# Cross-attention and routed experts: scores ahead of transpositions in the first and last pass, and high parts first in the last pair's output products

### What does this kernel compute?

```python
# x: 64 x 128 x 256, ctx: 64 x 128 x 192; 16 heads of 64; 8 experts, the best 2 for each token
def attention(x, context, w_q, w_k, w_v, w_o, b_o):
    q, k, v = (heads of x @ w_q, context @ w_k, context @ w_v)
    attn = softmax(einsum('bhid,bhjd->bhij', q, k) * 64 ** -0.5)
    out = einsum('bhij,bhjd->bhid', attn, v)
    return out.reshape(B, Sq, 1024) @ w_o + b_o

def experts(x, gate, W1, b1, W2, b2):
    raw_gate = softmax(x @ gate)                     # 8 experts
    gate_topk = best 2 of raw_gate, made to sum to 1
    h = relu(x @ W1[e] + b1[e]);  y = h @ W2[e] + b2[e]
    return sum over e of gate_topk[e] * y

x = x + attention(layernorm(x), ctx, ...)
x = x + experts(layernorm(x), ...)
```

### What does the change do?

In the passes of pair 0 and pair 31 each slot issues the scores ahead of the transpositions. In the two output products of the last pair, the 16 matmuls that need only the high part of the values' result come first and wait for ScalarE's copy, and the 8 that need the low part follow, with the wait for VectorE's subtraction ahead of them.

```diff
                     elif kind == "o":
 
-                        wait(pe, v_lo, it, "w2" if k == 0 else "w3")
+                        halves_of = "w2" if k == 0 else "w3"
+                        if isinstance(it, int) and it == PAIRS:
+
+                            wait(pe, v_hi, it - 1 if k == 0 else it, halves_of)
+                            for c in range(CHUNKS):
+                                for r in (1, 0):
+                                    pe.matmul(dst[:, 0:WIDE], ot[0][:, k, c, :], wo[r][:, c, :],
+                                              start=c == 0 and r == 1, stop=False)
+                            wait(pe, v_lo, it, halves_of)
+                            for c in range(CHUNKS):
+                                last = pe.matmul(dst[:, 0:WIDE], ot[1][:, k, c, :], wo[0][:, c, :],
+                                                 start=False, stop=c == CHUNKS - 1)
+                            last.then_inc(a_full.sem, 1)
+                            return
+                        wait(pe, v_lo, it, halves_of)
...
                         late, of = LATE[n]
+
+                        ahead = isinstance(it, int) and it in (0, PAIRS - 1)
+                        if has(it, CUR) and ahead:
+                            scores(it, n)
                         if has(it, of):
                             transposes(it, late, (n - 2) % 8)
-                        if has(it, CUR):
+                        if has(it, CUR) and not ahead:
                             scores(it, n)
```

### What did one profiled run look like?

The page is one execution under the profiler, slowest core; times in us unless marked ns, Lnnn a source line. Parts: engine busy times, 40 slices in busy tenths (PEclk is TensorE's granted clock), DMA queues, the critical chain, the costliest instruction groups (busy, mean ns, idle before and its releaser), DMA issues.

```text
span 1655.6 us, 44861 instructions
## 1 busy us (share of the span) xinstructions
PE 1619.5 (98%) x13844; PEld 1540.7 (93%) x13845; DVE 1267.8 (77%) x3309; ACT 1188.3 (72%) x3485; POOL 808.9 (49%) x920
## 2 busy tenths in 40 slices
PE   6999999999999999999999999999799999999997
PEld 6899999999999999999999999999799999999997
DVE  6677888777788877777887777778678777777775
ACT  5777777777777777777777777777566777777674
POOL 4244454454444445444444544444436555555555
PEclk9999999999999999999999999999999999999999
DMA  8032111112211111221111122111489855555554
GB/s 266 16 90 71 57 57 57 57 65 93 71 57 57 57 57 64 87 78 58 57 57 57 64 80 83 61 57 45 148 240 260 180 88 89 82 89 88 84 85 63
DMA packets 106299, 144.01 MB, mean 87 GB/s; under 512 B 12752, under 2 KB 88656, under 8 KB 106128
## 3 DMA queue, kind: packets, MB, share of 16 engines
q1 hardware_dynamic: 60800, 87.95, 16.4%
q0 software_dynamic: 26816, 37.32, 12.8%
q10 hardware_dynamic: 18640, 18.19, 4.1%
HBM read 76.05 MB, written 67.38 MB: 87 GB/s over the span
## 4 chain that ended last, share of the span: by engine, by line
PE 70%; issue 7%; DVE 7%; DMA 5%; DVEq 3%; POOL 2%; ACT 2%; POOLq 1%; ACTq 1%; SPq 0%
PE bank_a L1362 33%; PE bank_s L1362 11%; PE bank_t L1369 8%; PE bank_v L1395 8%; DMA out<-stage_room,number 5%; DVE hid L1290 3%; DVE stage_room L1307 3%; PE bank_a L1427 2%; PE bank_a L1428 2%; PE bank_a L1435 2%; PE bank_a L1436 2%; PE bank_a L1459 2%; DVEq L1302 1%; POOL out L713 1%; DVEq L1281 1%
## 5 line engine op out<-in xcount | busy, mean ns | idle before, releaser
L642 POOL TENSOR_TENSOR prob<-prob,inv 128x512 f32<-128x512 f32 x256 | 271.1, 1059 | 600.6 <-DVE inv L937 597.5
L755 ACT ACTIVATE prob<-bank_s,low 128x128 f32<-128x128 f32 x1024 | 361.7, 367 | 189.5 <-DVE low L932 186.1
L932 DVE TENSOR_REDUCE low<-bank_s 128x4 f32<-128x512 f32 x256 | 176.3, 689 | 208.9 <-PE bank_s L1362 206.4
L713 POOL DMA_INDIRECT out<-stage_room,number x142 | 230.8, 1625 | 53.8 <-issue 53.2
L755 ACT ACTIVATION_READ_ACCUMULATOR prob<-bank_s,low 128x1 f32 x1024 | 210.7, 206 | 0.0
L866 ACT ACTIVATE hidt_h<-hid 128x512 fp32r<-128x512 f32 x142 | 89.7, 632 | 125.7 <-DVE hid L1290 123.8
L959 DVE TENSOR_TENSOR kt_l<-bank_a,kt_h 64x512 fp32r<-64x512 f32 x256 | 173.3, 677 | 3.1 <-ACT kt_h L772 1.2
L1369 PE MATMUL bank_t<-ident,prob 128*128 128x128 f32 x1024 | 161.0, 280 | 9.6 <-POOL prob L642 9.5
L1362 PE MATMUL bank_s<-kt_l,qt_h 128*128 128x256 f32 x512 | 165.3, 323 | 0.0
L748 ACT ACTIVATE probt<-bank_t 128x512 f32<-128x512 f32 x256 | 152.8, 597 | 8.6 <-issue 6.2
L772 ACT ACTIVATE kt_h<-bank_a 64x512 fp32r<-64x512 f32 x256 | 151.5, 592 | 4.9 <-PE bank_a L1362 3.4
(11 more groups left out here) (227 smaller groups left out, 5291.8 us busy)
## 6 DMA issues: line engine op xcount, KB each, us to landing
stage_room<-lists ACTq DMA_DIRECT2D x67, 265.0 KB
halves<-stage_room SPq DMA_DIRECT2D x32, 512.0 KB
homes<-halves SPq DMA_DIRECT2D x16, 1024.0 KB, 5.6
xin<-in_x SPq DMA_DIRECT2D x32, 256.0 KB, 2.7
stage_room<-in_x SPq DMA_DIRECT2D x32, 256.0 KB
stage_room<-in_w SPq DMA_DIRECT2D x32, 256.0 KB, 4.1
out<-stage_room SPq DMA_DIRECT2D x32, 256.0 KB, 2.2
cin<-in_ctx SPq DMA_DIRECT2D x32, 128.0 KB, 2.4
```

What stands on the lines that cost most here:

```text
L642: pool.tensor_tensor(prob[:, n % 4, :, :], prob[:, n % 4, :, :], wide(inv[:, n % 4, :], P), ALU.mult).then_inc(s_norm.sem, 1)
L713: pool.indirect_dma_start(out, bass.IndirectOffsetOnAxis(ap=number[:, u, b:b + 1], axis=0), ysum[:, u, b, :], None, compute_op=ALU.add).th ...
L755: e = act.activation(prob[:, n % 4, h, :], bank_s[n % 2][:, h * P:(h + 1) * P], ACT.Exp, bias=low[:, n % 4, h:h + 1], scale=-1.0, accum_ou ...
L932: dve.tensor_reduce(low[:, n % 4, :], bank_s[n % 2][:, :].rearrange("p (h k) -> p h k", h=4), AX.X, ALU.min).then_inc(s_low.sem, 1)
```

### How long did it take before?

| what | value |
|---|---|
| time, median of 3 runs | 1654.01 us (1653.54 to 1655.09) |
| the profiled execution's own time, and its span | 1657.4 us, 1655.6 us |
| TensorE busy, share of the span | 1619.5 us, 98% |
| VectorE, ScalarE, GpSimd busy | 77%, 72%, 49% |
| TensorE busy 1170 to 1190 us, 1190 to 1200 us (end of the last pass and behind it) | 13.52 us of 20, 7.71 us of 10 |
| TensorE busy 30 to 60 us (first pass) | 25.67 us of 30 |
| TensorE busy 1320 to 1600 us (experts) | all of it |
| granted clock 48 to 52 us; 1189 to 1193 us; 1198 to 1203 us | 0.63; 0.57; 0.66 of full speed |
| DMA share 1220 to 1280 us (first experts' tiles) | 0.91 to 0.98 |

### Did it help?

Change in run time: -0.31%.

| | before | after |
|---|---|---|
| time, median | 1653.76 us (6 runs, 1651.70 to 1655.09) | 1648.83 us (6 runs, 1645.48 to 1653.19) |
| ratio | | 0.9969, 95% interval 0.9958 to 0.9980 |
| the profiled execution's own time, and its span | 1657.4 us, 1655.6 us | 1653.19 us, 1651.4 us |
| TensorE busy, mean granted clock | 1619.5 us, 0.995 | 1621.3 us, 0.992 |

The kernel is 4.9 us (0.31%) faster. The profiled execution after is the slowest of its six, and the profiled one before is above all six of its runs, so single spans are compared by stretch and not as a whole.

What follows compares the result with a forecast made beforehand. TensorE was taken to set the time of both changed parts. Gains of 2.9 + 0.8 + 2.4 + 1.5 = 7.6 us, less about 1 us for the experts, left 6.6 us: 1647.4 us, between 1641.5 and 1651.5.

Steps and rivals of the forecast that it cites:

- Scores hidden in the waits: First and last pass: ready scores fill two waits of each for GpSimd's softmax product, 4 x 0.72 = 2.9 us.
- The closed loop: Last pass: scores, minimum, inverse, product, transposition form a loop, so earlier scores make the next product earlier; 0.8 us.
- The output products: Last pair: two thirds of their work needs no low half; 1.75 us for the first, 0.7 us for the second, together 2.4.
- The clock: TensorE after its waits: shorter waits bring back 1.5 us of roughly 5 lost in three stretches at clock 0.57 to 0.66.
- The loss among the experts' first tiles: Expert part: first tiles need weights and rows from full DMA queues and can't all start earlier; about 1 us against the gain.
- The feared way to a slower kernel: Slots without a wait: transpositions 0.72 us later delay exponentials; four new waits with clock falls give near 1658 us; slower 0.04.

### Why was the prediction right, and which of its terms were not?

The main cause of the outcome is shown: TensorE, which sets the time, stands still less in three places. Profiles cut at the same events give 1.4 to 2.1 us in the first pass, 1.4 us in the last, and 2.2 us behind it, 5.0 to 5.7 us together; measured were 4.9 us (ratio 0.9969, interval 0.9958 to 0.9980) and, when the same kernel ran again, 7.4 us (0.9960, 0.9946 to 0.9974); the difference to 7.4 is taken up below, at the clock. With the scores' order alone the kernel was 4.4 us faster, with the output products alone 2.5 us. The forecast was 1647.4 us; the first median is 1648.83, the second 1646.62.

Scores hidden in the waits, forecast 4 x 0.72 = 2.9 us: right, with 2.8 to 3.5 us in the two passes. In the first profile after, the wait of 2.1 us in the first pass became 1.4 us, and the two long ones at the end of the last pass went from 2.0 to 0.8 us and from 1.8 to 1.0 us. The Trainium skill, TensorE: Matmul & The Clock Gate, in its section on what each phase of a matmul is for, says that TensorE keeps its matmuls in program order and pulls only weight loads ahead. The trace agrees: in the kernel before six ready scores stood 2.0 us behind a transposition whose input wasn't there. In the first pass the saving by medians was 2.1 us, where two times 0.72 is 1.4. Each profile has a slow clock stretch in that pass; where it comes ahead of the second wait, the wait takes up part of it (the wait was 1.6 and 1.85 us then, in the old order, and 2.25 us where it came behind). With it at 39 to 43 us the pass took 43.56 us in the old order and 42.16, 42.00 and 41.52 us in the new one: 1.4 to 2.0 us. Two profiles of one kernel, with the scores ahead alone, differ by 0.5 us here, so more than the forecast 1.4 is not shown.

The closed loop (earlier scores make the next softmax product earlier), forecast 0.8 us more in the last pass: not there as a gain on top. The last pass fell from 33.40 us (two profiles; 34.50 in a third, whose scores ran at half clock) to 32.00 us in all five, 1.40 us against 2.2 forecast with this term. The loop is not closed through TensorE alone: VectorE makes the minimum and the inverse only behind its fixed work for the experts' routing. The steps between softmax products show it. Before:

```profile
1174.67 1.04 POOL L642 TENSOR_TENSOR prob<-prob,inv 128x512 f32<-128x512 f32 x1 [1.56 <-DVE inv L937]
1178.09 1.19 POOL L642 TENSOR_TENSOR prob<-prob,inv 128x512 f32<-128x512 f32 x1 [1.43 <-DVE inv L937]
1182.61 1.04 POOL L642 TENSOR_TENSOR prob<-prob,inv 128x512 f32<-128x512 f32 x1 [3.12 <-DVE inv L937]
```

After (the change's second profile):

```profile
1171.75 1.03 POOL L642 TENSOR_TENSOR prob<-prob,inv 128x512 f32<-128x512 f32 x1 [1.62 <-DVE inv L937]
1174.31 1.19 POOL L642 TENSOR_TENSOR prob<-prob,inv 128x512 f32<-128x512 f32 x1 [0.58 <-DVE inv L937]
1178.83 1.04 POOL L642 TENSOR_TENSOR prob<-prob,inv 128x512 f32<-128x512 f32 x1 [3.13 <-DVE inv L937]
```

The first step shrank from 3.42 to 2.56 us, the second stayed at 4.52 us to the hundredth. Ahead of the third product the chain of waits (the change's first profile) runs through VectorE, with work on the routing (`rows`, `wo_t`) ahead of the minimum (`low`):

```profile
1178.66 1.37 DVE rows L1012 x2
1180.03 0.51 DVE wo_t L1183
...
1182.36 0.69 DVE low L932
```

No run took that work out, so that it sets the pace is read from the traces. In the new order 3 us of half clock in this pass changed nothing either: 32.00 us with and without it.

The output products, forecast 1.75 + 0.7 us because they need not wait for VectorE's low half: right. At full clock the waits for the low half were 1.85 and 1.00 us. In the change's second profile 0.26 and 0.27 us are left, and the stretch went from 10.66 to 8.49 us. Only the second of these is a wait for ScalarE's copy; the first ends with `run`, VectorE's last step on the experts' counts (timeline of TensorE):

```profile
1183.96 0.36 PE L1454 MATMUL bank_a<-wo_l,ot_h 128*128 128x264 f32 x1 [0.26 <-DVE run L979]
```

No wait came up ahead of the low matmuls.

The clock, forecast 1.5 us given back because the waits get shorter: its ground was wrong, its size is open. It took the slow stretches behind the waits of one profile for the work of those waits. The unchanged kernel, profiled again, had the same kind of waits and full clock there, and the stretch behind the last pass took 10.68 us against 14.50. Of these 3.8 us, 2.9 are the two output products, 4.46 and 4.68 us in the slow stretches against 3.14 us each; the other 0.9 is ScalarE's second copy, which started 2.14 us behind the values' first matmul instead of 1.22, at a recorded clock of 1.00, and its cause is open. About as much lay between the profiled execution of the kernel before (1657.4 us) and the median of its runs (1654.0), and the forecast counted part of it as recoverable.

Yet the runs leave room for the term. Of 28 runs of the kernel before whose clock is on record none has a mean granted clock above 0.996; of the 11 runs of the whole change six have 0.997. Among runs at 0.996 the kernel before has a median of 1653.6 us (11 runs) and the whole change 1647.8 us (4 runs): 5.8 us, about the 5.0 to 5.7 that the cut profiles give. All 11 runs of the whole change, both sets together, have a median of 1647.1 us, 6.9 us under the 1654.0 of the kernel before. So most of the gain is not the clock's, but about 1 us goes with a higher mean clock. Whether the shorter waits raise it, and where in the kernel, is not shown.

The loss among the experts' first tiles, forecast 1 us: not to be measured. From their first matmul to the end the four profiles with the output products as before have 452.0 to 452.2 us, the four with high parts first 451.2 to 453.2 us.

The feared way to a slower kernel, transpositions that come 0.72 us later and hold up the exponentials, did not come: the last pass shows three waits for GpSimd's product as before, each shorter, in the second profile of the change. So the two large terms, the scores and the output products, were right by their mechanism, and the nearness of the sum is in part luck: the 0.8 us of the closed loop and the 1 us of loss, neither of them found, all but cancel, and the 1.5 us for the clock rested on slow stretches that a second profile does not have behind those waits.

### What carries over to other kernels?

On an engine that works in program order, issue what is ready ahead of what waits, and begin a sum with the terms whose inputs come first; the gain is about the smaller of the wait and the work moved into it, as long as no other engine's work sets the pace: the last of the steps shown above stayed at 4.52 us. Cut traces at the same events, and take a second profile of the unchanged kernel before a slow stretch in the first one is put down to anything in the kernel.

### What did the runs show of the hardware?

TensorE's granted clock fell from 2.4 to 1.2 GHz for 3 to 7 us at a time, in every profile, and not always at the same places: 49 to 52, 1189 to 1192 and 1199 to 1202 us in one of the kernel before, 40 to 43 and 1183 to 1186 us in the other. Matmuls took longer by it: the same output product took 4.46 us in the one and 3.14 us in the other. In one execution of the whole change it fell after 7.3 us in which TensorE was recorded busy without a gap, the last half of them 32 matmuls of 8 columns and what came right behind. In six of the eight profiles the first pass's fall (or its second) began within these 32 or at most 1.2 us behind them; in the two others it came 8 us behind them, 0.7 to 0.8 us after the next wait. With the scores' order changed alone it stayed full behind waits of 1.85 and 1.00 us. The Trainium skill, TensorE: Matmul & The Clock Gate, in its section on what is actually happening, ties the clock to how busy TensorE has lately been. By the recorded busy time alone the place of the falls here can't be told, and why they moved from one execution of a kernel to the next stays open. The runs of the kernel before spread over 10.6 us, 1661.71 at a mean clock of 0.991 down to 1651.15 at 0.996, so a difference of 0.3% needed several runs of each kernel.
